# A graph network kernel: a shorter further counting pass, key copies between weight parts, counts stored by ScalarE's queue

### What is the reference?

```python
seg = edge_type * n + dst                              # 34 types
agg = segment_sum(x[src], seg)                         # per type and target node
mean = agg / maximum(cnt, 1)
h1 = einsum('rni,rio->no', mean, W_rel) + x @ W_root + b_rgcn
...
h = concatenate([x, node_emb[node_type]], axis=-1)     # third stage, 3 node types
count = segment_sum(one_hot(edge_type_3), dst)         # 3 types
...
agg = segment_sum(msg / count, dst)
```

### What was edited?

The key copies of ScalarE move between its splits of the next weight's parts 3 and 4. The first store of the counts is issued from ScalarE's queue after the key units, and SyncE loads all units without a break. The pass count is at least 2 (so the loop runs from 1 to below 2); two further numbers say how many column groups and key pairs a pass takes, all if the fullest key has over 512 edges, one otherwise. SyncE stores in the pass pair by pair. The node embeddings are written right after the edge positions, before the first unit, and their loads are issued before the first unit's loads.

```diff
--- before.py
+++ after.py
@@ -1335,7 +1335,8 @@
         loads = sb("loads", [EP, 2, EC], F32)
         rank = sb("rank", [EP, EC], F32)
         over = sb("over", [EP, EC], F32)
-        passes = sb("passes", [1, 1], I32)
+        passes = sb("passes", [1, 3], I32)
+        again = sb("again", [1, 1], F32)
         slot_src2 = sb("slot_src2", [SLOT, tiles2], F16)
         slot_dst2 = sb("slot_dst2", [SLOT, tiles2], F32)
         cnt_flat = sb("cnt", [NP, keys * HALF], U16)
@@ -1411,8 +1412,20 @@
         def pass_number(p):
             return nc.s_assert_within(p, 1, passes_max - 1, skip_runtime_bounds_check_because="passes_max bounds their number")
+        def column_group(n):
+            return nc.s_assert_within(n, 0, list_units - 1, skip_runtime_bounds_check_because="list_units bounds their number")
+
+        def pair_number(k):
+            return nc.s_assert_within(k, 0, key_units - 1, skip_runtime_bounds_check_because="key_units bounds their number")
+
         def count_passes(eng):
-            return eng.value_load(passes[0:1, 0:1], min_val=1, max_val=passes_max)
+            return eng.value_load(passes[0:1, 0:1], min_val=2, max_val=passes_max)
+
+        def columns_again(eng):
+            return eng.value_load(passes[0:1, 1:2], min_val=1, max_val=list_units)
+
+        def pairs_again(eng):
+            return eng.value_load(passes[0:1, 2:3], min_val=1, max_val=key_units)
         def has_third(eng, u):
             return eng.value_load(plan[0:1, 1, bass.ds(u, 1)], min_val=0, max_val=1)
@@ -1459,30 +1472,22 @@
             for i, a in enumerate((second.src, second.dst, second.etype)):
                 sp.dma_start(raw[:, i, :], a.rearrange("(p c) -> p c", p=EP)).then_inc(edges_loaded, 16)
-            load(0, True)
             with nc.allow_non_contiguous_dma(reason="five node types per partition"):
                 sp.dma_start(type_i[:], second.node_types.rearrange("(k p) -> p k", p=NP)).then_inc(types_loaded, 16)
             sp.dma_start(emb_rows[:], second.emb.unsqueeze(0).broadcast_to([NP, emb_count, emb_dim])).then_inc(types_loaded, 16)
-            def store_counts():
-                sp.dma_start(second.adj.rearrange("(t k) p c -> p (t k) c", t=second.kinds),
-                             cnt.rearrange("p (t a) c -> p t (a c)", a=2)).then_inc(adj_stored, 16)
-
-            def load_units(first, end):
-                with sp.Fori(first, end) as u:
-                    load(nc.s_assert_within(u, 1, units - 1, skip_runtime_bounds_check_because="as above"), False)
-
+            load(0, True)
             end = count(sp)
-            split = w_rel.shape[0]
-            load_units(1, split)
-            sp.wait_ge(key_copied, keys + 1)
-            store_counts()
-            load_units(split, end + 1)
-            sp.wait_ge(adj_stored, 16)
+            with sp.Fori(1, end + 1) as u:
+                load(nc.s_assert_within(u, 1, units - 1, skip_runtime_bounds_check_because="as above"), False)
             with sp.Fori(1, count_passes(sp)) as n:
                 p = pass_number(n)
-                sp.wait_ge(key_copied, keys * p + keys + 1)
-                store_counts()
-                sp.wait_ge(adj_stored, 16 * p + 16)
+                pairs = pairs_again(sp)
+                with sp.Fori(0, pairs) as m:
+                    k = pair_number(m)
+                    sp.wait_ge(key_copied, keys * p + 2 * k + 3)
+                    sp.dma_start(second.adj[bass.ds(k, 1), :, :].rearrange("a p c -> p (a c)"),
+                                 cnt[:, bass.ds(2 * k, 2), :].rearrange("p a c -> p (a c)")).then_inc(adj_stored, 16)
+                sp.wait_ge(adj_stored, 16 * key_units * p - 16 * key_units + 16 * pairs + 16)
                 sp.sem_inc(waited, 1)
             sp.wait_ge(w_loaded[fc - 1], 16 * end + 16)
             sp.sem_inc(waited, 1)
@@ -1607,9 +1612,8 @@
                     act.wait_ge(w_used, fc * u + f + 1)
                     split_w(u + 1, f)
-                if key_pair is not None:
-                    for b in range(2):
-                        copy_key(key_number(2 * key_pair + b))
+                    if f >= fc - 3 and key_pair is not None:
+                        copy_key(key_number(2 * key_pair + f - (fc - 3)))
                 def take_y(tiles):
                     act.wait_ge(w_used, fc * u + fc)
@@ -1632,6 +1636,9 @@
                 one_unit(unit(n))
             with act.Fori(0, key_units) as n:
                 one_unit(unit(n + list_units), n)
+            act.wait_ge(key_copied, keys + 1)
+            nc.scalar.dma_start(second.adj.rearrange("(t k) p c -> p (t k) c", t=second.kinds),
+                                cnt.rearrange("p (t a) c -> p t (a c)", a=2)).then_inc(adj_stored, 16)
             with act.Fori(list_units + key_units, count(act)) as n:
                 one_unit(unit(n))
@@ -1671,8 +1678,11 @@
                 dve.wait_ge(summed, 1)
                 then(v.tensor_reduce(most[:], ps_b[0:1, 256 + keys:256 + 2 * keys], AX_X, ALU.max))
-                then(v.tensor_scalar(passes[:], most[:], 1.0 / room, (room - 1) / (2 * room), ALU.mult, ALU.add))
-                then(v.tensor_scalar(passes[:], passes[:], 1, None, ALU.max))
+                then(v.tensor_scalar(passes[:, 0:1], most[:], 1.0 / room, (room - 1) / (2 * room), ALU.mult, ALU.add))
+                then(v.tensor_scalar(passes[:, 0:1], passes[:, 0:1], 2, None, ALU.max))
+                then(v.tensor_scalar(again[:], most[:], float(room), None, ALU.is_gt))
+                then(v.tensor_scalar(passes[:, 1:2], again[:], float(list_units - 1), 1.0, ALU.mult, ALU.add))
+                then(v.tensor_scalar(passes[:, 2:3], again[:], float(key_units - 1), 1.0, ALU.mult, ALU.add))
                 then(v.tensor_scalar(before[:], ps_b[0:EP, 256:256 + keys], 1.0, None, ALU.subtract))
                 then(v.tensor_tensor(before[:, 1:keys], before[:, 1:keys], ends[:, 0:keys - 1], ALU.subtract))
                 for k in range(keys):
@@ -1699,6 +1709,21 @@
                 then(v.scalar_tensor_tensor(over[:], key[:], float(LOTS), over[:], ALU.mult, ALU.add))
                 then(v.tensor_tensor(hi[:], hi[:], over[:], ALU.add))
+            def embeddings():
+                dve.wait_ge(types_loaded, 32)
+                then(v.tensor_copy(type_f[:], type_i[:]))
+                for t in range(emb_count):
+                    ins = v.tensor_scalar(is_type[:, t, :], type_f[:], float(t), None, ALU.is_equal)
+                then(ins)
+                for t in range(emb_count):
+                    for k in range(NT):
+                        to = second.h[:, k, width:width + emb_dim]
+                        if t == 0:
+                            ins = v.tensor_scalar(to, emb_rows[:, t, :], is_type[:, t, k:k + 1], None, ALU.mult)
+                        else:
+                            ins = v.scalar_tensor_tensor(to, emb_rows[:, t, :], is_type[:, t, k:k + 1], to, ALU.mult, ALU.add)
+                    then(ins)
+
             def columns(n, before=0):
                 dve.wait_ge(columns_used, n + before + 1)
                 at = bass.ds(COLUMNS * n, COLUMNS)
@@ -1769,6 +1794,7 @@
             v.engine_nop().then_inc(g_ready, 2)
             positions()
+            embeddings()
             make_pick(0)
             for j in range(UNIT):
                 split_e(0, j)
@@ -1789,7 +1815,7 @@
             dve.wait_ge(key_copied, keys + 1)
             with dve.Fori(1, count_passes(dve)) as n:
                 p = pass_number(n)
-                dve.wait_ge(adj_stored, 16 * p)
+                dve.wait_ge(adj_stored, 16 * key_units * p - 16 * key_units + 16)
                 done = [0]
                 def then_again(ins):
@@ -1801,30 +1827,19 @@
                 tiles_of_edges(then_again)
                 assert done[0] == PASS_STEPS
                 dve.sem_inc(waited, 1)
-                with dve.Fori(0, list_units) as n:
-                    columns(n, list_units * p)
+                with dve.Fori(0, columns_again(dve)) as n:
+                    columns(column_group(n), list_units * p)
                 take_lists(p)
-                with dve.Fori(0, key_units) as n:
+                pairs = pairs_again(dve)
+                with dve.Fori(0, pairs) as n:
                     for b in range(2):
                         k = key_number(2 * n + b)
                         key_onehots(k, b, keys * p)
                         dve.wait_ge(key_counted, keys * p + k + 3)
                         at = cnt[:, bass.ds(k, 1), :].rearrange("p a c -> p (a c)")
                         v.tensor_tensor(at, at, ps_b[0:NP, 0:HALF], ALU.add).then_inc(key_copied, 1)
-
-            dve.wait_ge(types_loaded, 32)
-            then(v.tensor_copy(type_f[:], type_i[:]))
-            for t in range(emb_count):
-                ins = v.tensor_scalar(is_type[:, t, :], type_f[:], float(t), None, ALU.is_equal)
-            then(ins)
-            for t in range(emb_count):
-                for k in range(NT):
```

(14 more changed lines are left out.)

### What did one profiled run look like?

How to read it: one execution, slowest core, us unless ns; L and a number is a source line. 1 busy time by engine, 2 the same in 40 slices (tenths; PEclk the granted TensorE clock), 3 DMA queues, 4 the chain that set the end, 5 groups by cost and what they waited for, 6 DMA issues and landing times. The chain is left out here.

```text
span 2107.0 us, 31131 instructions
## 1 busy us (share of the span) xinstructions
PE 1732.3 (82%) x10275; PEld 1582.0 (75%) x10276; DVE 1239.7 (59%) x2229; ACT 625.6 (30%) x839; POOL 370.0 (18%) x302
## 2 busy tenths in 40 slices
PE   2865199999989999994233399899999999999988
PEld 1744199899878888883121399789998999999988
DVE  7879777676765667545645364724454443444463
ACT  3000155565644555542000322212222211222221
POOL 6020255554533434321000000000000000000000
PEclk9885599999999999996555699899999999999999
DMA  4000289797967787764000311122221211222211
GB/s 143 28 10 1 83 243 257 220 261 219 266 197 210 204 240 209 227 164 107 0 0 15 119 53 53 53 58 77 76 65 43 64 51 45 60 63 65 63 49 52
DMA packets 86370, 232.45 MB, mean 110 GB/s; under 512 B 10355, under 2 KB 24521, under 8 KB 86314
## 3 DMA queue, kind: packets, MB, share of 16 engines
q1 hardware_dynamic: 66970, 160.50, 23.8%
q0 software_dynamic: 19344, 71.18, 14.5%
HBM read 190.01 MB, written 41.64 MB: 110 GB/s over the span
## 5 line engine op out<-in xcount | busy, mean ns | idle before, releaser
L923 PE MATMUL layers_ps_o<-layers_w_hi,layers_g_hi 128*125 128x384 f32 (+1 forms) x1040 | 362.4, 348 | 4.4 <-DVE layers_w_lo L787 3.2
L924 PE MATMUL layers_ps_o<-layers_w_lo,layers_g_hi 128*125 128x384 f32 (+1 forms) x1040 | 360.9, 347 | 0.0
L925 PE MATMUL layers_ps_o<-layers_w_hi,layers_g_lo 128*125 128x384 f32 (+1 forms) x1040 | 360.6, 347 | 0.0
L948 PE MATMUL layers_ps_g<-a,h_hi 125*128 125x316 f32 x840 | 197.5, 317 | 54.2 <-DVE h_lo L409 41.3
L1897 PE MATMUL l_means_ps<-l_means_w_hi,l_means_g_hi 128*128 128x512 f32 (+1 forms) x912 | 237.3, 341 | 0.0
L1583 ACT CAST l_means_w_hi<-l_means_w_raw 128x768 fp32r<-128x768 f32 x209 | 174.8, 839 | 204.8 <-PE l_means_ps L1897 183.6
L1897 PE MATMUL l_means_ps<-l_means_w_hi,l_means_g_lo 128*128 128x512 f32 (+1 forms) x912 | 235.0, 339 | 0.0
L1897 PE MATMUL l_means_ps<-l_means_w_lo,l_means_g_hi 128*128 128x512 f32 (+1 forms) x912 | 234.2, 338 | 0.0
L1744 DVE TENSOR_TENSOR l_means_w_lo<-l_means_w_raw,l_means_w_hi 128x768 fp32r<-128x768 f32 x209 | 190.8, 946 | 61.2 <-ACT l_means_w_hi L1583 53.0
L923 PEld LDWEIGHTS layers_ps_o<-layers_w_hi,layers_g_hi 128*125 128x125 f32 x1040 | 194.2, 187 | 14.4 <-issue 4.5
L925 PEld LDWEIGHTS layers_ps_o<-layers_w_hi,layers_g_lo 128*125 128x125 f32 x1040 | 193.9, 186 | 5.5
(11 more groups left out here) (318 smaller groups left out, 2582.3 us busy)
## 6 DMA issues: line engine op xcount, KB each, us to landing
l_means_w_raw<-in_L_gnn_W_rel SPq DMA_DIRECT2D x210, 384.0 KB
layers_w_raw<-in_L_gnn_w_rel SPq DMA_DIRECT2D x39, 384.0 KB, 3.5
layers_w_raw<-in_L_gnn_w_rel SPq DMA_DIRECT2D x21, 448.0 KB, 3.8
layers_a_raw<-adj SPq DMA_DIRECT2D x9, 769.0 KB
layers_w_raw<-in_L_gnn_W SPq DMA_DIRECT2D x18, 384.0 KB, 4.8
l_means_list_now<-targets SPq DMA_DIRECT2D x35, 192.0 KB
layers_w_raw<-in_L_gnn_w_root SPq DMA_DIRECT2D x13, 384.0 KB, 3.7
adj<-l_means_cnt SPq DMA_DIRECT2D x2, 2307.1 KB
```

The source lines that it names most:

```text
L923: t.matmul(out, g_hi[:, f, rows], w_hi[:, f, cols], start=(f == 0), stop=False)
L924: t.matmul(out, g_hi[:, f, rows], w_lo[:, f, cols], start=False, stop=False)
L925: mm = t.matmul(out, g_lo[:, f, rows], w_hi[:, f, cols], start=False, stop=(f == fc - 1))
L948: mm = t.matmul(ps_g[:, buf, at:at + PART[p]], rows[:, k, f * 128:(f + 1) * 128], a[:, k, cols], start=(k == 0 and part == 0), stop=(k == ...
```

### How fast was the old version?

| | us |
|---|---|
| time, median of 3 (2108.29 to 2109.33) | 2109.06 |
| the profiled execution, its time | 2108.71 |
| its span | 2107.0 |
| TensorE busy with matmuls | 1732.3 (82%) |
| VectorE busy | 1239.7 (59%) |
| ScalarE busy | 625.6 (30%) |
| last matmul of the last unit starts | 963.20 |
| further pass: first and last VectorE operation start | 974.11, 1150.48 |
| second store of the counts is issued (2307.1 KB) | 1150.99 |
| next block's first load is issued | 1175.56 |

### Did it help?

Faster: a run takes 9.5% less time than it did.

The changed kernel took 1909.2 us (median of 4 runs, 1906.05 to 1909.8), the kernel before 2109.16 us (median of 4). The ratio is 0.905, with a 95% interval of 0.9034 to 0.9065: about 200 us or 9.5% less.

What follows compares the result with a forecast made beforehand. TensorE was taken to bound the weight units, then VectorE and TensorE alternating in the further pass, then a store. Terms: 162 + 10 + 18 + 18.5 - 6.5 = 202 us, so 2109 - 202 = 1907 us, range 1897 to 1921.

Steps and rivals of the forecast that it cites:

- The pass ran, and ran whole; one group and one pair will be left, 162 us less.: Further counting pass after the weight units: no key overflows, so sixteen column groups (66.7 us) and fourteen pairs (95.4 us) go.
- VectorE will start the pass about 10 us sooner, since the list it waits for no longer queues behind the counts store.: Before the further pass: with the first store on ScalarE's queue, VectorE's 13.65 us list wait shrinks, starting about 10 us earlier.
- The block's end will be set by VectorE's last sums instead of the store, 18 us less.: Behind the pass: pair stored in about 3 us, adj_all sums (about 5 us) set the end; next load 18 us sooner.
- TensorE's 18.7 us of waiting for the first key's copy will go.: In fifteen key units: ScalarE's copy, made between weight parts, is ready during the fifth part; nearly all 18.7 us go.
- The embeddings cost 4.5 us before the first unit.: Ahead of the first unit, where VectorE is awaited: ten accumulations (2.84 us) with their neighbours add 4.5 us.
- About 2 us for three small operations and register loads.: Added work of the change: three small operations and register loads cost about 2 us.

### Why the prediction came near, and the step of it that failed

The prediction was 1907 us, the time 1909.2 us. The main cause of the outcome is the shorter further pass: from VectorE's first operation of the pass to its last addition the trace has 176.4 us before and 16.3 us after, and with only the whole pass put back the kernel took 2066.02 us, 156.8 of the 200 us.

- *The pass ran, and ran whole; one group and one pair will be left, 162 us less.* Held. It was read from the rows, not from the program's count: seventeen groups of edge columns 4.17 us apart and fifteen pairs of keys 6.81 us apart stood in the trace, on the path, with TensorE and VectorE taking turns. That no key overflows was argued from the mean of 354 edges per key against room for 512; the new trace, with one group and one pair, shows it. Why the pass ran at all was not known then: with the count forced to 1 the loop, from 1 to below 1, still ran its body once (1907.64 us, both stores in the trace). The stretch shrank by 160.1 us: 66.7 and 95.4 us, less 1.9 us of idle time ahead of the first group and the first key.
- *VectorE will start the pass about 10 us sooner, since the list it waits for no longer queues behind the counts store.* This step failed in size. The gap between TensorE's last product and the pass shrank from 10.56 to 3.34 us, 7.2 us. The list was in time, but VectorE then waited 3.42 us until the store itself had landed, since it may not add to the counts while the store reads them. ScalarE's queue freed SyncE's and did not make the store fast: it took 46.7 us, at 110 GB/s while little else moved and at 19 GB/s beside weights and gathered rows. The prediction priced the wait that went and did not ask which one stood behind it. Nor did it price the issue for ScalarE, whose work in the unit beside the store came 1.7 us late and made that unit 1 us longer. Counted from ScalarE's work right before the store, VectorE started the pass after 47.3 to 47.7 us in six profiles with the store on ScalarE's queue and after 53.8 and 53.9 us in the two with it on SyncE's: the queue is worth 6.4 us, not 10. With the store alone back on SyncE's queue the gap was 10.86 us again and the time 1913.71 us, 4.5 us more. The wait itself stands earlier than it must: VectorE's first addition to the counts starts at 965.77, 13.0 us behind the landing, and none of its operations in between writes them. A wait put right before that addition would free about 3 us, an estimate from these rows; it was not tried.
- *The block's end will be set by VectorE's last sums instead of the store, 18 us less.* Held: 25.08 us from the last addition to the next load became 6.51. With all 2307 KB stored again behind the short pass the gap was 25.11 us and the time 1926.0 us.
- *TensorE's 18.7 us of waiting for the first key's copy will go.* Held: no such wait is left, and with the copies put back behind the weight parts it was 18.7 us again and the time 1929.13 us. That the stretch of all units shrank by 18.8 us, nearly the same number, is in part luck: from unit 17 to unit 32, the stretch with the key copies, it gave 19.5 us (334.8 to 315.4, and to 313.4 in other profiles), the unit beside the store took 1.1 us back, and the last one gave 0.5 us.
- *The embeddings cost 4.5 us before the first unit.* Held: the first matmul came 4.67 us later, the three small operations with it. The way to see this was that they had been free before: they ran while the 24.6 us store was under way. With the embeddings put back behind the short pass the time was 1908.94 us, no better: the short store no longer hides them there, so the move costs 4.5 us at one place and spares them at the other.
- *About 2 us for three small operations and register loads.* Near: 0.5 us for the operations, before the first unit, and in the pass 1.26 us more ahead of the first group and 0.67 us ahead of the first key. The profile books the idle time there to nothing but "issue", so that it is the reading of the two further counts is argued, and the 1.26 us are 0.3 us in three other profiles with the same code there.

The terms sum to 202 us in the prediction and 200.0 us in the spans: 2.8 us are missing in the step of the pass's earlier start, and the other terms together gave 0.8 us more than they were put at.

### What carries over to other kernels?

Look in the trace for work whose result is nothing: a loop "for the rare case" may run on every input, and its rows say so where the program's bounds seem to say no. When a wait is taken away by moving a transfer to another queue, ask what the waiting engine needs next, and when that lands, and put the wait for it right before the first operation that needs it. When a long transfer at a block's end becomes short, price everything that it used to hide. A copy that frees a buffer for another engine belongs as early in its own engine's order as its input allows, not behind splits that wait for later products.

### What did the runs show of the hardware that was not expected?

- A counted loop whose two bounds are equal ran its body once in this program: with bounds 1 and 1 there was one full round of TensorE's, VectorE's and SyncE's work, the same as with 1 and 2 (1907.64 and 1909.2 us). Whether the chip or the instructions written for the loop make it so is open.
- A store of 2307 KB issued by SyncE made its next small issue take 23.02 us (before) and 25.76 us (store back on SyncE's queue) instead of 0.34 us. A unit beside the same store on ScalarE's queue took about 1 us longer (27.0 to 27.3 us against 26.1 twice): behind the issue (0.58 us between two of its operations) ScalarE's next split came 4.02 us after its first scaling instead of 2.36.
- The same store with nothing beside it took at most 24.6 us, at 108 to 109 GB/s with the 16 DMA engines busy for 0.33 of the time, from SyncE's queue; on ScalarE's it ran at 110 GB/s while little else moved and at 19 GB/s beside weights and gathered rows, 46.7 us in all.
- In the kernel with ScalarE's key copies put back behind the weight parts, TensorE's granted clock fell to 0.50 for some 3 us inside the last unit, behind a pause of 1.85 us, and returned to 1.00 while it worked on. In the kernel with all counts stored again behind the short pass, a pause of 1.88 us at the same place (before 932.34 us) was followed by a granted clock of 1.00 throughout, so the pause alone does not explain it.
